# Rotary embedding in an attention and expert block: the rotation's partner rows by SBUF transfers instead of by projections

### What is the reference?

```python
q = x @ Wq.T + bq          # the same for k
q = split(q)               # b, h, t, 8
half = 4
rot = concatenate([-q[..., half:], q[..., :half]], axis=-1)
q = q * cos + rot * sin
att = softmax(mask(q @ k.T / sqrt(8)))
```

### What does the change do?

From batch 2 on, only the own rows are projected, and VectorE evicts each product twice: times the cosine into `rope`, times the sine into a free tile `side`. Four transfers from SBUF to SBUF then bring the 32-row blocks of `side` to their neighbours' places in `rope`, and GpSimd subtracts instead of adding, because the signs of the sine table belong to the other half. Projections stand in steps 3 and 5, evictions in steps 4 and 6. Batches 0 and 1 are as before.

```diff
-PROJ_STEPS = (3, 5, 6, 8)
-ROPE_STEPS = (4, 6, 7, 9)
+PROJ_STEPS = (3, 5)
+ROPE_STEPS = (4, 6)
...
+        side = Y[:, 0, 2, :]
...
+            def swap_halves(b, t):
+
+                wait("rope_sb", 4 * b + 2 * t + 2)
+                for c in range(4):
+                    sp.dma_start(rope[32 * c:32 * c + 32, 2 * t + 1, :], side[32 * (c ^ 1):32 * (c ^ 1) + 32, :])\
+                        .then_inc(s["side_in"], 16)
...
                 den_in(i, 1 - par)
+                if a:
+                    swap_halves(i + 2, 0)
                 max_out(i, 1)
                 den_out(i)
                 max_rows(i, par, 1)
                 den_back(i)
+                if a:
+                    swap_halves(i + 2, 1)
...
+            def project_own(b, par, t):
+
+                if t == 0:
+                    pe.wait_ge(s["hT_sb"], b + 1)
+                misc = take_bank(OWN_BANK, "rope_sb", 4 * b + 2 * t + 2)
+                pe.matmul(misc, wq4[:, 2 * t, :], hT[:, par, :], start=True, stop=True).then_inc(s["proj_ps"], 2)
...
                     if a and t in PROJ_STEPS:
-                        project(i + 2, par, PROJ_STEPS.index(t))
+                        project_own(i + 2, par, PROJ_STEPS.index(t))
...
             def rope_sum(b, t):
                 wait("rope_sb", 4 * b + 2 * t + 2)
+                join = ALU.add
+                if not isinstance(b, int):
+                    wait("side_in", 64 * (2 * b + t - 2))
+                    join = ALU.subtract
...
+            def rope_own(b, t):
+                dve.wait_ge(s["proj_ps"], 4 * b + 2 * t + 2)
+                if t == 0:
+                    dve.wait_ge(s["parts_sb"], 2 * b)
+                dve.wait_ge(s["side_in"], 64 * (2 * b + t - 3))
+                for k, (dst, table) in enumerate(((rope[:, 2 * t, :], "cos"), (side[:, :], "sin"))):
+                    dve.scalar_tensor_tensor(dst, MISC[OWN_BANK], bq4[:, 2 * t:2 * t + 1], cf[table], ALU.add, ALU.mult).then_inc(s["rope_sb"], 1)
...
                     if a and t in ROPE_STEPS:
-                        rope_part(i + 2, ROPE_STEPS.index(t))
+                        rope_own(i + 2, ROPE_STEPS.index(t))
```

More of the change, by code:

```diff
@@ L234, in adaln_moe_block @@
         PROJ_BANK, X_BANK, V_BANK, H2_BANK, ROUTE_BANK, OUT_BANK, ATT_BANK = (0, 0, 1, 0), 0, 0, 0, 0, 1, 1
-        PV_BANK, MAX_BANK = 1, (0, 1)
+        PV_BANK, MAX_BANK, OWN_BANK = 1, (0, 1), 0
         qk_scr = nc.dram_tensor("qk_scr", [2, 2, 2, TERMS, 64, T], BF16).ap()
@@ L246, in adaln_moe_block @@
         names = """x0_in x1_in x_in first_in ones_set w_in wo_in cleared rows_cleared V_zero silu_steps modT_ps mod_steps scb_sb modR_ps modR_sb ln_in gb_steps twice scratch_zero
-            statA rstdA xnA rsA_steps hT_ps hT_sb proj_ps rope_sb ropesum r1_sb part1 part2 parts_sb
+            statA rstdA xnA rsA_steps hT_ps hT_sb proj_ps rope_sb side_in ropesum r1_sb part1 part2 parts_sb
             parts_out fill0 fill1 v_ps v_sb job_ps job_free mT_ps mhigh mrow_sb mrow_out m_in0 m_in1
@@ L948, in rope_sum @@
                 wait("rope_sb", 4 * b + 2 * t + 2)
+                join = ALU.add
+                if not isinstance(b, int):
+                    wait("side_in", 64 * (2 * b + t - 2))
+                    join = ALU.subtract
                 if t == 0:
                     a, c = [rope[:, k, :].rearrange("p (a t q) -> p a t q", a=QT, t=2) for k in range(2)]
-                    pool.tensor_tensor(qsum[:, :].rearrange("p (a q t) -> p a t q", a=QT, t=2), a, c, ALU.add).then_inc(s["ropesum"], 1)
+                    pool.tensor_tensor(qsum[:, :].rearrange("p (a q t) -> p a t q", a=QT, t=2), a, c, join).then_inc(s["ropesum"], 1)
                 else:
-                    pool.tensor_tensor(rope[:, 2, :], rope[:, 2, :], rope[:, 3, :], ALU.add).then_inc(s["ropesum"], 1)
+                    pool.tensor_tensor(rope[:, 2, :], rope[:, 2, :], rope[:, 3, :], join).then_inc(s["ropesum"], 1)
             def rest1(b, t):
@@ L1342, in _ @@
             dve.sem_inc(s["job_free"], MAX_BANKS)
+            dve.sem_inc(s["side_in"], 64)
             for h in range(H - LAG):
```

### What did one profiled run look like?

The page is one execution under the profiler, slowest core; times in us unless marked ns, Lnnn a source line. Parts: engine busy times, 40 slices in busy tenths (PEclk is TensorE's granted clock), DMA queues, the critical chain, the costliest instruction groups (busy, mean ns, idle before and its releaser), DMA issues.

```text
span 646.9 us, 12392 instructions
## 1 busy us (share of the span) xinstructions
PE 471.8 (73%) x3526; PEld 274.4 (42%) x3526; DVE 430.8 (67%) x1242; ACT 273.0 (42%) x494; POOL 372.8 (58%) x502
## 2 busy tenths in 40 slices
PE   3568998999989989999999985100049998877300
PEld 2224554455544544555445443100017666656300
DVE  4858868878787687886768315687884655431197
ACT  1421765675565755766566671000002333232022
POOL 3836275664673747637654443692046777777363
PEclk9957999999999999999899998555558999898855
DMA  8445425236044261451530195110011322221634
GB/s 231 100 105 115 104 52 135 62 67 152 20 109 128 50 152 35 90 131 40 123 92 3 36 273 159 41 9 0 0 27 43 111 88 83 83 83 53 183 106 130
DMA packets 92114, 58.33 MB, mean 90 GB/s; under 512 B 38480, under 2 KB 86736, under 8 KB 92048
## 3 DMA queue, kind: packets, MB, share of 16 engines
q1 hardware_dynamic: 88576, 51.04, 30.8%
q0 software_dynamic: 3072, 6.49, 3.4%
q10 hardware_dynamic: 432, 0.39, 0.3%
HBM read 31.91 MB, written 25.99 MB: 90 GB/s over the span
## 4 chain that ended last, share of the span: by engine, by line
PE 34%; DVE 25%; issue 15%; POOL 7%; DMA 6%; ACT 6%; SPq 4%; DVEq 1%; POOLq 0%; ACTq 0%
PE S L537 10%; DVE nmx L1239 6%; PE S L489 5%; PE S L509 4%; PE S L742 3%; ACT PT L798 3%; POOL PT L1110 3%; DVE rope L1428 2%; PE S L546 2%; POOL acc_scr L1118 2%; PE S L733 2%; PE S L468 2%; DVE rope L1206 2%; DMA den_scr<-Y 1%; SPq L291 1%
## 5 line engine op out<-in xcount | busy, mean ns | idle before, releaser
L1239 DVE TENSOR_REDUCE nmx<-S 128x1 f32<-128x448 f32 (+6 forms) x352 | 188.1, 583 | 73.5 <-PE S L491 70.8
L798 ACT ACTIVATE PT<-S 128x512 f32<-128x512 f32 x320 | 167.5, 599 | 93.8 <-PE S L509 93.8
L971 POOL TENSOR_SCALAR_AFFINE_SELECT PT<-PT 128x256 f32<-128x256 f32 x256 | 97.5, 432 | 96.5 <-ACT PT L798 96.5
L489 PE MATMUL S<-Kt,Qt 96*128 96x512 bf16 (+7 forms) x512 | 112.6, 298 | 17.5 <-DVE nmx L1239 15.0
L509 PE MATMUL S<-Qt,Kt 98*128 98x512 bf16 (+3 forms) x512 | 97.1, 300 | 7.6 <-ACT PT L798 3.9
L537 PE MATMUL S<-PT,V 128*32 128x512 f32 (+3 forms) x1056 | 81.3, 450 | 3.4 <-POOL PT L971 1.9
L1110 POOL DMA_INDIRECT PT<-h_scr,Qt x48 | 50.6, 1053 | 50.0 <-issue 44.6
L491 PE MATMUL S<-masks 128*128 128x64 bf16 (+2 forms) x352 | 73.4, 211 | 0.0
L489 PEld LDWEIGHTS S<-Kt,Qt 96*128 96x128 bf16 x512 | 42.9, 100 | 64.0 <-DVE nmx L1239 41.4
L509 PEld LDWEIGHTS S<-Qt,Kt 98*128 98x128 bf16 x512 | 40.4, 97 | 50.2 <-ACT PT L798 21.3
L1118 POOL DMA_INDIRECT acc_scr<-PT,Qt x48 | 49.3, 1027 | 19.3 <-issue 13.4
(11 more groups left out here) (206 smaller groups left out, 707.5 us busy)
## 6 DMA issues: line engine op xcount, KB each, us to landing
Qt<-qk_scr SPq DMA_DIRECT2D x32, 192.0 KB, 3.6
Kt<-qk_scr SPq DMA_DIRECT2D x32, 192.0 KB, 3.7
qk_scr<-parts SPq DMA_DIRECT2D x31, 192.0 KB, 2.8
acc_scr<-zrow SPq DMA_DIRECT2D x2, 2048.0 KB, 12.2
V<-in_w SPq DMA_DIRECT2D x16, 256.0 KB, 3.2
qk_scr<-parts SPq DMA_DIRECT2D x31, 128.0 KB, 2.8
h_scr<-h SPq DMA_DIRECT2D x9, 256.0 KB, 3.7
X<-in_x SPq DMA_DIRECT2D x8, 256.0 KB, 4.6
```

Of the source, the lines that this page charges most:

```text
L489: pe.matmul(bank[:, e * w:e * w + w], queries, Kt[0:TROWS, par, j, 0:w], start=(e == 0), stop=False)
L798: act.activation(o, bank if k < 2 else bank.rearrange("p (h n) -> p h n", h=2), ACT.Exp, scale=SCALE)\
L971: pool.affine_select(out=block[:, :, t, :], in_=block[:, :, t, :], compare_op=ALU.is_ge, fill=0.0, base=QH * t, pattern=[[0, 4], [1, QH]], ...
L1239: dve.tensor_reduce(nmx[:, hf, t % 2, first:first + pairs, t // 2], S[:, EXP_BANKS + n % MAX_BANKS, 0:pairs * w].rearrange("p (e n) -> p e ...
```

### What were the times without the change?

| | |
|---|---|
| median of 3 runs (lowest to highest) | 651.99 us (650.93 to 658.03) |
| the profiled execution: time, span | 648.83 us, 646.9 us |
| TensorE, VectorE, ScalarE, GpSimd busy | 471.8, 430.8, 273.0, 372.8 us |
| projections (line 468): matmuls, median of one | 64, 644 ns (two make one projection) |
| rotation evictions (line 1206): count, median | 32, 742 ns |
| writes of parts to DRAM, issue to landing | 2.8 us |
| chain that ended last, by engine | PE 34%, DVE 25%, issue 15%, POOL 7%, DMA 6% |

### What was expected?

The prediction took TensorE as the loop's limit (busy 46.6 of 50 us), with VectorE setting the pace in steps 4 to 7. Its terms summed to -1.0 us a batch, -6 us for six batches: 646.0 us, range 640 to 653.

### Faster or slower?

New time over old: 1.0246, so slower.

| | |
|---|---|
| after, median of 4 runs (lowest to highest) | 667.72 us (665.92 to 671.12) |
| before, median of 4 runs | 651.54 us (650.93 to 658.03) |
| ratio after to before, with 95% interval | 1.0246 [1.0208, 1.0284] |
| the profiled execution after: time, span | 666.13 us, 664.1 us |

A forecast was written before the change was run, and what follows sets the result against it.

The forecast's parts named there:

- VectorE sets the pace in steps 4 to 7: Steps 4 to 7 of a batch: VectorE reduces and rotates almost without a pause, though it has slack overall, 40.0 of 50 us.
- The projection taken from step 6: Step 6, where VectorE sets the pace: of its 1.07 us only 0.3 us counted as saved per batch.
- the one from step 8: Projection removed from step 8, where VectorE has rest: its 1.07 us counted in full as saved per batch.
- The value matmuls no longer wait 0.23 us: Value matmuls: the wait for a rotation that held their bank goes, saving 0.23 us per batch.
- The bunched evictions cost 0.2 us: Before step 7: one more 0.74 us VectorE operation, mostly absorbed by the 0.53 us pause for the denominators, costs 0.2 us.
- the sum of the terms: Per batch: -1.07 - 0.3 - 0.23 + 0.2 + 0.4 = -1.0 us.
- The second pair of evictions waits 0.4 us for the swap: Second rotation pair: would begin near 163.6, the first swap lands about 164.0, so 0.4 us of waiting per batch.
- the four issues: First swap: issued behind the transfer at 159.86, four issues at 0.33 us each, ending near 161.5.
- the landing: First swap: 2.8 us to landing, as for the writes of parts, so there about 164.0.
- A batch is 1.0 us shorter: Each of the six changed batches: -1.0 us, so -6 us in all.
- The way to the other side: Swap lands 2 us late, holding up maxima: about +1.0 us a batch, 658 us; slower by over 1% had chance 0.13.

The follow-up runs named there:

- the second profiled execution: The changed kernel run again without an edit, on the chip of the run with two side tiles and the unused projection: 665.25 us, ratio 1.0217 to the kernel before.

### Why was the prediction wrong?

The main cause of the slowdown is a wait that the change made on VectorE, and the drop of TensorE's clock that this wait brought on. The partner rows of the queries and of the keys pass through one `side` tile, so VectorE's second rotation pair has to wait in step 6 until the first swap has landed (0.53 us), and this pair stands ahead of maxima that TensorE needs. TensorE then idles for about 1.5 us, its granted clock falls from 1.0 to 0.5 behind that, and the value matmuls take 3.6 instead of 2.36 us, in five of the six batches that the change touches, in both profiled executions. With a second side tile and nothing else changed the kernel took 656.3 us instead of 665 to 668, with all transfers still made. With the wait left in and the idle time merely filled by an unused projection it took 658.0 us. So the wait and the drop belong together: either remedy takes away most of the loss.

In what follows a batch is timed from its write of the denominators to DRAM, which comes shortly ahead of the batch's first rotation eviction, and the first batch is the first of the six. In both profiled executions of the changed kernel it is the one without a drop of the clock.

- *TensorE is the limit of the loop, but VectorE sets the pace in steps 4 to 7.* Both held, and the second decides, because the change acts there: a 1.1 us projection added to step 6 of the kernel with two side tiles moved nothing, the value matmuls of step 7 started 10.02 us behind the denominators with it and without it.
- *The projection taken from step 6 counts 0.3 us, the one from step 8 in full, 1.07 us.* The first brought nothing, as that added projection shows. The second brought 0.77 us: from the value matmuls of step 7 to the next ones 4.61 us instead of 5.38, in the first batch.
- *The value matmuls no longer wait 0.23 us for the rotation that held their bank.* That wait did go, but the value matmuls started later all the same.
- *The bunched evictions cost 0.2 us.* This is the term of the sum that was mis-sized. With two side tiles, so without the wait for the swap, the value matmuls of step 7 still started 10.0 us behind the denominators, where the kernel before has 9.1 to 9.5. The prediction let VectorE's pause for the denominators absorb most of the added 0.74 us. That pause did vanish, but two evictions in a row in step 6 also stop the maxima for 1.3 us while TensorE waits for a bank. Up to the value matmuls of step 7 the sum of the terms was +0.1 us; in the first batch, which has no drop, it was +1.5 us (10.59 instead of 9.05 behind the denominators). The two side tiles took 0.6 us off this; with the evictions spread over four steps it was 9.4 us in the batches without a drop.
- *The second pair of evictions waits 0.4 us for the swap.* Measured: 0.53 us. The parts were off in opposite directions: the four issues took 2.50 us instead of 1.3, and the landing 2.0 us (median) instead of 2.8.
- *A batch is 1.0 us shorter.* The first changed batch was 0.75 us longer (42.80 instead of 42.05).
- *What the prediction had no term for: the clock.* It took TensorE's idle time at its length, and not at what it brings behind it. This term at nothing is the step that failed most: the five batches with a drop took 8.8 us more than five like the first, and 7.9 us in the second profiled execution. The kernel before also took 2.3 us more for these five than for five like its first. That leaves at most 6.5 and 5.6 us for the drops, 1.1 to 1.3 us each, of the 11.4 us by which the changed kernel was behind at the last write of the denominators (in the first execution). The Trainium skill has this on its page "TensorE: Matmul & The Clock Gate", in the section "A second HAM failure mode: psum-queue depth-cycling": frequent short idle times between groups of matmuls, as PSUM banks are cycled, let the clock swing between its two levels, and throughput is lost though the matmuls at full clock are as fast as ever. The trace agrees on the kind, though one wait in a batch was enough here: 2.36 us at full clock and 3.6 us behind a wait of 1.5 us for a bank.
- *The way to the other side* was named rightly as a mechanism, the second pair holding up the maxima until TensorE runs out of banks, and priced at 658 us for a swap that lands 2 us late. It needed no late swap: a wait of 0.53 us behind the bunched evictions was enough once the drop of the clock came on top.

The transfers themselves cost little: without them, and with two side tiles, the kernel took 652.9 us, with them 656.3. How that difference comes about was not shown; four of the five batches without a drop took 42.2 us with them, and those without them 42.3 us. Open too is when a pause brings a drop. The length of one wait does not decide it: behind 1.4 and 1.5 us the clock stayed in the first batch of the two executions and fell in the later ones, and at the end of a batch it fell in some batches of five of the seven kernels, the one before included, where no single wait was longer than 0.6 us. Also open is the part behind the loop, where before and after run the same instructions: it was 5.8 us longer in the first profiled execution of the changed kernel and 2.7 us in the second, with differing lengths of low clock.

Even without the wait and the drops in step 7 the change brings nothing: 654.4 us (with a second side tile and the unused projection) and 656.3 us (with the tile alone) beside 653.2. What is won behind step 7 (0.77 us) is for the most part lost ahead of it, since four instead of three evictions now stand ahead of the reductions of step 7 (10.0 instead of 9.1 to 9.5 us). With three ahead of them, as before, and one side tile it was 9.4 us and a batch without a drop took 41.7 to 42.2 us instead of 42.1 to 42.7, but two batches had a drop in step 5 and the kernel took 656.8 us. A second side tile and spread evictions together were not run.

### What carries over to other kernels?

Ask of each stretch which engine sets the pace there, and not of the loop: work taken from an engine that waits in that stretch is worth nothing, and one more operation on the other engine costs most of its length (here about 0.6 of 0.74 us). A tile reused within one iteration turns a transfer's latency into a wait of the engine that fills it; a second tile was worth 9 to 11 us here, far more than the 24 matmuls. And count an idle time of TensorE with the slow work that may follow it: here a wait of 1.5 us cost another 1.1 to 1.3 us behind it, and filling it with useless work made the kernel faster.

### What was not expected of the hardware?

- The granted clock fell to half behind a single wait of 1.4 to 2.0 us (not in the first batch, where the wait was 1.4 and 1.5 us) in a loop in which TensorE is busy for nine tenths of the time. Behind waits of 0.95 us in the same step it did not fall; behind one of 1.2 us in step 5 it fell in two of six batches. At the end of a batch, where the longest wait is 0.58 us, it fell in one batch of six in the kernel before and in three of six in the one without transfers.
- A transfer of 32 partitions of 2 KB each within SBUF took about 0.6 us to issue on SyncE (four in 2.50 us), where those that spread the reciprocals took 0.33 us (eight in 2.64). The median from issue to landing was 2.0 us. The Trainium skill puts the fixed part of a transfer at about 2.0 us on its page "DMA: Bandwidth & Descriptors", section "Anatomy of one DMA — SWDGE (gpsimd) path"; that is stated for transfers issued by GpSimd. The 2.0 us here are of the same size, but they are from SyncE's queue, and the moving of 64 KB is in them.
